# An interaction tower for 512 rows: the last two row groups turned together, class copies split, waits and dummy transposes on TensorE changed

## The chip, the cores and the metric

One core of a Trainium2 chip runs the whole kernel in one launch. Its engines are TensorE (PE; its weight loads are listed apart as PEld), VectorE (DVE), ScalarE (ACT), GpSimd (POOL) and SyncE (SP). The metric is the device time of one execution in microseconds (us). Timed executions give a median; one further execution was recorded by the profiler, and all rows below are of that one.

## The reference

For each of 512 samples 26 table rows are looked up, the dense row is put in front of them, all pairs of the 27 rows are multiplied, and a small network follows. Cut to what matters:

```python
e = jnp.stack([tbl_0[ids[:, 0]], ..., tbl_25[ids[:, 25]]], axis=1)          # 512 x 26 x 128
combined = jnp.concatenate([dense[:, None, :], e], axis=1)                  # 512 x 27 x 128
interactions = jnp.einsum('bfd,bgd->bfg', combined, combined)
z = jnp.concatenate([dense, interactions[:, iu0, iu1]], axis=1)             # upper triangle, 351 pairs
h = jnp.concatenate([z, dense], axis=1)                                     # 607
h = jnp.maximum(h @ W_top1 + b_top1, 0.0)                                   # 512
h = jnp.maximum(h @ W_top2 + b_top2, 0.0)                                   # 256
y = h @ W_top3                                                              # 512 x 1
```

The tables have 1000 to 125,000 rows; everything is in fp32.

## The kernel before, in words

All engines run at once, each through its own list of instructions, written out by hand, and they wait for each other by semaphores (`wait_ge`). The order of the work on an engine is the order in which its block issues it; no planner stands between.

**Table stage.** Ten small tables (`ONE_HOT`) are not gathered: SyncE loads them whole, in chunks of 128 rows (8 or 10 chunks a table, 90 in all). A chunk's rows that the samples want are picked by a matmul with a one-hot matrix 128 x 512. The chunk is split in a rounded high part (ScalarE, `split_hi`, L390) and the low rest (VectorE, `split_lo`, L487), so each chunk takes two matmuls, L258 and L259. VectorE makes the one-hot of 73 chunks (`make_hot`, L497), ScalarE those of the last one or two chunks of each table (L401, L407). VectorE goes table by table: the low part of a chunk, then its one-hot; for table 0 the first one-hots come first. The last low piece of a table holds all of ScalarE's chunks. TensorE waits in `hot_products` (L244) for the low part (L249) and for the one-hot (L252 or L256). Ahead of the last table's pieces VectorE adds the two dense weight blocks into `w1x` (L556), since the dense row stands in the input twice.

Products of two tables lie in neighbouring PSUM banks; when the second is done, ScalarE copies both into `feat` (`keep_classes`, L416, the copy is L420), 1024 elements per partition, the samples of all four tiles of 128. `hot_feat_ready` counts these copies: one for the dense row, then five.

**Gathers.** The other 16 tables are gathered by GpSimd, one indirect DMA per table and tile of 128 samples (L230, 64 in all, tile by tile), in four groups of four per tile. Group (t, g) is turned on TensorE by four transposes (`turn_rows`, L262) and copied to `feat` by ScalarE (`keep_rows`, L424). Two banks take turns, so a group waits for the copy of the group two before it. Where groups stand is written in `FIRST_FILL` (behind the products of a table), `MID_FILL` (between the two halves of the gram of tile 0) and `FILL`: for each tile t three lists, ahead of its pair transposes, behind them (and behind layer 3 of the tile before), and ahead of the next tile's gram, behind two blocks of layer 1.

**Gram and network.** For each tile TensorE makes the pair products in two halves of 64 samples (`gram_products`, L274; each of the 512 samples counts as two matmuls and two weight loads in the profile). The first half waits for the features. VectorE packs the pairs (`pack`: L507, L517), TensorE turns them (`turn_pairs`, L291), VectorE copies them back (`keep_pairs`, L524). Layer 1 has four blocks per tile, each a dense product (`layer1_dense`, L311) and three pair products (L320); layers 2 and 3 are L333 and L340. The order on TensorE in the loop over tiles (L364 to L376): two blocks of layer 1 of the tile before, a row list, half the gram, the other two blocks, the other half, layer 2, a row list, pair transposes, layer 3, a row list. For tile 0 the two dense products stand ahead of the pair transposes.

**Warm-up.** Ahead of all, TensorE transposes the identity matrix 24 times into `out_ps` (L347), with no use of the result.

Of the kernel before, what the change touches and what calls it, by code (L numbers as in the profile page):

```python
# [4 lines left out]
BATCH, DIM = 512, 128  # L5
TABLES = 26
FEATURES = TABLES + 1
P = 128
# [26 lines left out]


MID_FILL = [(1, 3)]
FILL = [([(2, 0)], [], []), ([(2, 1), (2, 2)], [(2, 3)], []), ([(3, 0), (3, 1)], [(3, 2)], [(3, 3)]), ([], [], [])]


WARM_UP = 24
GRAM_BLOCKS = [(0, 16), (16, 32)]


# [23 lines left out]
def dlrm_tower_kernel(nc, dense, ids, hot_ids, tables, w_dense, w_pairs, b1, w2, b2, w3, out):  # L68
# [3 lines left out]
    with ExitStack() as ctx:  # L72
# [92 lines left out]
        def dve_chunks(q):  # L165
            return chunks(q) - ACT_CHUNKS[q]
# [69 lines left out]
        def _(pe):  # L236
# [7 lines left out]
            def hot_products(q):  # L244
                if q >= 4 and q % 2 == 0:
                    pe.wait_ge(hot_feat_ready, 1 + (q - 2) // 2)
                for k in range(chunks(q)):
                    if k <= dve_chunks(q):
                        pe.wait_ge(lo_ready, pieces_before(q) + k + 1)  # L249
                    if k < dve_chunks(q):  # L250
                        at = dve_chunks_before(q) + k
                        pe.wait_ge(hot_ready, at + 1)  # L252
                        moving = hot[:, at % HOT_RING, :]
                    else:
                        at = act_chunks_before(q) + k - dve_chunks(q)
                        pe.wait_ge(act_hot_ready, at + 1)  # L256
                        moving = act_hot[:, at % ACT_RING, :]
                    nc.tensor.matmul(hot_ps[:, q % 4, :], table_hi[:, q % HI_RING, k, :], moving, start=k == 0, stop=False)  # L258
                    nc.tensor.matmul(hot_ps[:, q % 4, :], table_lo[:, q % LO_RING, k, :], moving,  # L259
                                     start=False, stop=k == chunks(q) - 1).then_inc(hot_used, 1)  # L260
# [13 lines left out]
            def gram_products(t, first, end):  # L274
                if first == 0:
                    pe.wait_ge(feat_ready, (t + 1) * NG)
                    if t == 0:
                        pe.wait_ge(hot_feat_ready, 1 + (NQ + 1) // 2)
                        pe.wait_ge(spare_zero, 1)
                    if t >= 1:  # L280
                        pe.wait_ge(gram_ready, t)
                for i in range(first, end):
                    for j in range(4):
                        b = t * P + 32 * j + i
                        last = nc.tensor.matmul(gram_ps[32 * j:32 * j + STAT, i, 0:MOVING],  # L285
                                                flat_feat[:, b * SLOTS:b * SLOTS + STAT], feat[:, b, 0:MOVING],
                                                start=True, stop=True)
                if end == P // 4:
                    last.then_inc(gram_done, 1)
# [9 lines left out]

            def layer1_dense(t, m):  # L300
                if t == 0 and m == 0:
                    pe.wait_ge(w1_in, 48)
                    pe.wait_ge(w1x_ready, 1)
                    pe.wait_ge(dense_t_ready, 1)
                if t >= 1 and m == 0:
                    pe.wait_ge(h2_odd, t)
                if t >= 1 and m == 1:
                    pe.wait_ge(h1_odd, 2 * t)
                if m >= 2:
                    pe.wait_ge(h1_odd if m % 2 else h1_even, 2 * t + 1)  # L310
                nc.tensor.matmul(h1_ps[m], w1x[:, m * P:(m + 1) * P], dense_t[:, t * P:(t + 1) * P],  # L311
                                 start=True, stop=False)
# [24 lines left out]
            def layer3(t):  # L337
# [3 lines left out]
                                            start=k == 0, stop=k == H2C - 1)  # L341
                last.then_inc(y_done, 1)

            def warm_up():
                pe.wait_ge(ident_ready, 1)
                for n in range(WARM_UP):
                    nc.tensor.transpose(out_ps[:, n % 4, :], ident[:, :], ident[:, :])  # L347

            warm_up()
            for q in range(NQ):  # L350
# [8 lines left out]
            turn_rows(FILL[0][0])  # L359
            layer1_dense(0, 0)  # L360
            layer1_dense(0, 1)
            turn_pairs(0)
            turn_rows(FILL[0][1])
            for t in range(1, TILES):  # L364
                layer1(t - 1, 0, with_dense=t > 1)
# [18 lines left out]
        def _(act):  # L384
# [31 lines left out]
            def keep_classes(q):  # L416

                act.wait_ge(hot_used, chunks_before(q + 1))
                first = q - q % 2
                nc.scalar.copy(feat[:, 0:BATCH, 1 + first:2 + q],  # L420
                               hot_ps[:, first % 4:q % 4 + 1, :].rearrange("d s b -> d b s")
                               ).then_inc(hot_feat_ready, 1)

            def keep_rows(groups):  # L424
                for t, g in groups:
# [55 lines left out]
        def _(dve):  # L481
# [69 lines left out]
                if piece >= 1:  # L551
                    make_hot(0, piece + 2, min(piece + 3, dve_chunks(0)))
            for q in range(1, NQ):
                if q == NQ - 1:
                    dve.wait_ge(w1_in, 48)
                    nc.vector.tensor_tensor(w1x[:, :], w1d[:, 0, :], w1d[:, 1, :], ALU.add).then_inc(w1x_ready, 1)  # L556
                for piece in range(len(pieces(q))):
                    split_lo(q, piece)
                    make_hot(q, piece, min(piece + 1, dve_chunks(q)))
            pack(0)  # L560
            keep_pairs(0)
            for t in range(1, TILES):
# [46 lines left out]
```

## Time and profile before

| what | us |
|---|---|
| timed executions, median of 3 (lowest, highest) | 112.88 (111.85, 113.15) |
| profiled execution, its own time | 111.03 |
| its span, first to last instruction | 109.2 |
| TensorE matmuls busy, 1516 | 99.6 |
| VectorE busy, 196 | 63.8 |
| ScalarE busy, 85 | 58.5 |
| GpSimd busy, 71 | 63.9 |

How to read it: an engine's busy time is an average over stages that differ. The table stage lies up to about 57 us; then come the four tiles. Busy time of matmuls includes the time in which one passes through the array behind another. "Issue" as the end of a wait means that the profile shows nothing that the engine waited for.

### The profile page before, as it was taken

How to read it: one execution, taken by the hardware profiler on the slowest of the kernel's cores; microseconds unless marked ns; L12 is line 12 of the kernel's file. 1: busy time of each engine (PE TensorE's matmuls, PEld its weight loads, DVE VectorE, ACT ScalarE, POOL GpSimd, SP SyncE). 2: the span in 40 equal slices, each digit the busy share in tenths (PEclk: the TensorE clock that was granted, in tenths of full speed). 3: DMA queues.
4: the chain of work that ended last, by engine and by line, in shares of the span. 5: the costliest groups of instructions: out<-in, count | busy, mean ns of one | idle time of the engine just before them, and what ended most of it. 6: DMA issues, size and time to landing. Idle time of an engine off the chain costs nothing.

```text
span 109.2 us, 3599 instructions
## 1 busy us (share of the span) xinstructions
PE 99.6 (91%) x1516; PEld 78.8 (72%) x1516; DVE 63.8 (58%) x196; ACT 58.5 (54%) x85; POOL 63.9 (58%) x71
## 2 busy tenths in 40 slices
PE   4999999999999999999987658999999997987992
PEld 4976457755777887867556547989888986976990
DVE  4098999999999999999920072017111721054111
ACT  4076698999999999999323221104601183110220
POOL 2777777777777776877777767777777200000000
PEclk9999999999999999999999999999999999999999
DMA  1599999667564999222122222222211200000000
GB/s 29 189 369 360 392 382 317 160 227 241 152 235 137 364 310 261 63 54 51 48 60 65 50 54 48 62 68 51 54 54 48 54 0 0 6 6 6 0 0 1
DMA packets 6350, 13.73 MB, mean 126 GB/s; under 512 B 1886, under 2 KB 3038, under 8 KB 6334
## 3 DMA queue, kind: packets, MB, share of 16 engines
q1 hardware_dynamic: 4286, 9.30, 25.2%
q0 software_dynamic: 2048, 4.20, 14.5%
q8 instruction: 12, 0.20, 0.7%
q14 instruction: 4, 0.03, 0.1%
HBM read 13.49 MB, written 0.00 MB: 124 GB/s over the span
## 4 chain that ended last, share of the span: by engine, by line
PE 85%; DVE 4%; DMA 4%; issue 4%; ACT 1%; SPq 0%; DVEq 0%
PE work_ps L258 23%; PE work_ps L259 19%; PE gram_ps L285 11%; PE work_ps L320 10%; PE work_ps L333 7%; PE rows_ps L271 6%; DMA hot_ids_sb<-hot_ids 4%; PE work_ps L311 4%; PE work_ps L340 2%; PE work_ps L296 2%; DVE hot L497 1%; DVE gram L507 1%; ACT feat L429 1%; DVE pairs L517 1%; DVE pairs_t L524 1%
## 5 line engine op out<-in xcount | busy, mean ns | idle before, releaser
L230 POOL DMA_INDIRECT rows<-tbl,ids_sb x64 | 63.1, 986 | 20.6 <-issue 19.2
L497 DVE TENSOR_SCALAR hot<-hot_ids_sb,row_no 128x512 fp32r<-128x512 int16 x73 | 36.4, 501 | 2.9 <-DMA hot_ids_sb<-hot_ids 2.9
L258 PE MATMUL work_ps<-hot,table_hi 128*128 128x512 f32 x73 | 31.5, 431 | 0.3 <-DVE table_lo L487 0.3
L259 PE MATMUL work_ps<-hot,table_lo 128*128 128x512 f32 x73 | 28.8, 394 | 0.0
L487 DVE TENSOR_TENSOR table_lo<-table,table_hi 128x128 fp32r<-128x128 f32 (+1 forms) x83 | 23.2, 289 | 0.5 <-ACT table_hi L390 0.5
L258 PEld LDWEIGHTS work_ps<-hot,table_hi 128*128 128x128 f32 x73 | 13.7, 187 | 12.1 <-issue 9.0
L285 PE MATMUL gram_ps<-feat 128*32 128x26 f32 x1024 | 12.9, 194 | 3.1 <-issue 1.9
L429 ACT COPY feat<-rows_ps 128x512 f32<-128x512 f32 x16 | 11.1, 718 | 7.8 <-PE rows_ps L271 7.8
L390 ACT CAST table_hi<-table 128x1280 fp32r<-128x1280 f32 (+2 forms) x11 | 11.7, 1062 | 6.2 <-DMA table<-tbl 6.2
L529 DVE TENSOR_SCALAR h<-work_ps,b_sb 128x128 f32<-128x128 f32 x8 | 2.8, 351 | 20.7 <-PE work_ps L320 20.7
L285 PEld LDWEIGHTS gram_ps<-feat 128*32 128x32 f32 x1024 | 10.9, 109 | 5.5 <-issue 3.4
L259 PEld LDWEIGHTS work_ps<-hot,table_lo 128*128 128x128 f32 x73 | 13.8, 189 | 1.3
L320 PE MATMUL work_ps<-pairs_t,w1p 117*128 117x128 f32 x96 | 13.3, 276 | 0.7 <-DVE pairs_t L524 0.7
L320 PEld LDWEIGHTS work_ps<-pairs_t,w1p 117*128 117x128 f32 x96 | 11.9, 191 | 0.8 <-DVE pairs_t L524 0.8
L401 ACT ACTIVATE distance<-hot_ids_sb,minus_row_no 128x512 f32<-128x512 int16 x17 | 12.3, 723 | 0.2
L507 DVE STREAM_TRANSPOSE gram<-gram_ps 128x416 f32<-128x416 f32 x8 | 4.9, 617 | 12.6 <-PE gram_ps L285 12.5
L407 ACT ACTIVATE act_hot<-distance 128x512 fp32r<-128x512 f32 x17 | 10.8, 633 | 0.5
L436 ACT ACTIVATE h<-work_ps,b_sb 128x128 f32<-128x128 f32 x8 | 2.9, 367 | 14.5 <-PE work_ps L320 14.5
L420 ACT COPY feat<-work_ps 128x1024 f32<-128x1024 f32 x5 | 7.5, 1508 | 3.7 <-PE work_ps L259 3.7
L271 PE MATMUL rows_ps<-ident,rows 128*128 128x128 f32 x64 | 9.3, 275 | 0.1
L333 PE MATMUL work_ps<-h,w_sb 128*128 128x128 f32 x64 | 8.4, 282 | 1.0 <-issue 1.0
L333 PEld LDWEIGHTS work_ps<-h,w_sb 128*128 128x128 f32 x64 | 7.6, 191 | 1.3 <-issue 1.2
(35 smaller groups left out, 71.4 us busy)
## 6 DMA issues: line engine op xcount, KB each, us to landing
table<-tbl SPq DMA_DIRECT2D x5, 640.0 KB, 4.4
table<-tbl SPq DMA_DIRECT2D x4, 512.0 KB, 8.6
rows<-tbl,ids_sb POOLq DMA_INDIRECT x64, 3.8
hot_ids_sb<-hot_ids SPq DMA_DIRECT2D x1, 768.0 KB, 10.4
w1p<-w_pairs SPq DMA_DIRECT2D x1, 702.0 KB
table<-tbl SPq DMA_DIRECT2D x2, 256.0 KB, 4.6
w1d<-w_dense SPq DMA_DIRECT2D x1, 512.0 KB
w_sb<-w SPq DMA_DIRECT2D x1, 512.0 KB, 8.7
```

The lines of the kernel that those rows point to most:

```text
L230: nc.gpsimd.indirect_dma_start(rows[:, t, c - GATHER0, :], None, tables[f - 1], bass.IndirectOffsetOnAxis(ap=ids_sb[:, t, f - 1:f], axis=0 ...
L258: nc.tensor.matmul(hot_ps[:, q % 4, :], table_hi[:, q % HI_RING, k, :], moving, start=k == 0, stop=False)
L259: nc.tensor.matmul(hot_ps[:, q % 4, :], table_lo[:, q % LO_RING, k, :], moving, start=False, stop=k == chunks(q) - 1).then_inc(hot_used, 1)
L271: last = nc.tensor.transpose(rows_ps[:, n % 2, s, :], rows[:, t, c - GATHER0, :], ident[:, :])
L285: last = nc.tensor.matmul(gram_ps[32 * j:32 * j + STAT, i, 0:MOVING], flat_feat[:, b * SLOTS:b * SLOTS + STAT], feat[:, b, 0:MOVING], star ...
L320: last = nc.tensor.matmul(h1_ps[m], w1p[:, n, m * P:(m + 1) * P], pairs_t[:, n, :], start=False, stop=n == PAIR_TILES - 1)
L333: last = nc.tensor.matmul(h2_ps[m], w2_sb[:, k, m * P:(m + 1) * P], h1[:, k, :], start=k == 0, stop=k == H1C - 1)
L390: nc.scalar.copy(table_hi[:, q % HI_RING, first:end, :], table[:, q % TABLE_RING, first:end, :]).then_inc(hi_ready, 1)
L401: nc.scalar.activation(distance[:, :], hot_ids_sb[:, q, :], ACT.Abs, bias=minus_row_no[:, counts.index(chunks(q)), k:k + 1]).then_inc(dist ...
L429: nc.scalar.copy(feat[:, t * P:(t + 1) * P, c0:c0 + k], rows_ps[:, n % 2, 0:k, :].rearrange("d s b -> d b s")).then_inc(feat_ready, 1)
L487: nc.vector.tensor_tensor(table_lo[:, q % LO_RING, first:end, :], table[:, q % TABLE_RING, first:end, :], table_hi[:, q % HI_RING, first:e ...
L497: nc.vector.tensor_scalar(hot[:, n % HOT_RING, :], hot_ids_sb[:, q, :], row_no[:, counts.index(chunks(q)), k:k + 1], None, ALU.is_equal).t ...
```

## The change

- The last two row groups of tile 3, (3,2) and (3,3), stand in one list, behind layer 3 of tile 1; the list ahead of the gram of tile 3 is empty.
- The class copy behind the last table becomes two: samples 0 to 127 (tile 0) first, then 128 to 511. The gram of tile 0 waits for the first; the gram of tile 1 and the first dense product wait for the second.
- TensorE waits for the low part only in table 0, and in each table once, for the last piece. VectorE makes the low part of a chunk ahead of its one-hot in tables 1 to 9.
- `w1x` is added behind all tables instead of ahead of the last one.
- The warm-up has 28 transposes; ten more stand ahead of the pair transposes of tile 0 and seven behind them (`keep_warm`).

```diff
-FILL = [..., ([(3, 0), (3, 1)], [(3, 2)], [(3, 3)]), ([], [], [])]
+FILL = [..., ([(3, 0), (3, 1)], [(3, 2), (3, 3)], []), ([], [], [])]
-WARM_UP = 24
+WARM_UP, WARM_PACK, WARM_PAIRS = 28, 10, 7
...
                 for k in range(chunks(q)):
-                    if k <= dve_chunks(q):
-                        pe.wait_ge(lo_ready, pieces_before(q) + k + 1)
                     if k < dve_chunks(q):
+                        if q == 0:
+                            pe.wait_ge(lo_ready, k + 1)
                         at = dve_chunks_before(q) + k
                         pe.wait_ge(hot_ready, at + 1)
                         moving = hot[:, at % HOT_RING, :]
                     else:
+                        if k == dve_chunks(q):
+                            pe.wait_ge(lo_ready, pieces_before(q) + k + 1)
...
                     if t >= 1:
                         pe.wait_ge(gram_ready, t)
+                    if t == 1:
+                        pe.wait_ge(hot_feat_ready, 2 + (NQ + 1) // 2)
...
             def layer1_dense(t, m):
                 if t == 0 and m == 0:
+                    pe.wait_ge(hot_feat_ready, 2 + (NQ + 1) // 2)
...
+            def keep_warm(count):
+                for n in range(count):
+                    nc.tensor.transpose(out_ps[:, n % 4, :], ident[:, :], ident[:, :])
+
             def warm_up():
                 pe.wait_ge(ident_ready, 1)
-                for n in range(WARM_UP):
-                    nc.tensor.transpose(out_ps[:, n % 4, :], ident[:, :], ident[:, :])
+                keep_warm(WARM_UP)
...
             layer1_dense(0, 0)
             layer1_dense(0, 1)
+            keep_warm(WARM_PACK)
             turn_pairs(0)
+            keep_warm(WARM_PAIRS)
...
-                nc.scalar.copy(feat[:, 0:BATCH, 1 + first:2 + q],
-                               hot_ps[:, first % 4:q % 4 + 1, :].rearrange("d s b -> d b s")
-                               ).then_inc(hot_feat_ready, 1)
+                for b0, b1 in [(0, P), (P, BATCH)] if q == NQ - 1 else [(0, BATCH)]:
+                    nc.scalar.copy(feat[:, b0:b1, 1 + first:2 + q],
+                                   hot_ps[:, first % 4:q % 4 + 1, b0:b1].rearrange("d s b -> d b s")
+                                   ).then_inc(hot_feat_ready, 1)
...
             for q in range(1, NQ):
-                if q == NQ - 1:
-                    dve.wait_ge(w1_in, 48)
-                    nc.vector.tensor_tensor(w1x[:, :], w1d[:, 0, :], w1d[:, 1, :], ALU.add).then_inc(w1x_ready, 1)
                 for piece in range(len(pieces(q))):
                     split_lo(q, piece)
                     make_hot(q, piece, min(piece + 1, dve_chunks(q)))
+            dve.wait_ge(w1_in, 48)
+            nc.vector.tensor_tensor(w1x[:, :], w1d[:, 0, :], w1d[:, 1, :], ALU.add).then_inc(w1x_ready, 1)
             pack(0)
```

## Rows read from the trace of the kernel before

**Rows 1.** The chain that ended last, share of the span by engine.
```profile
PE 85%; DVE 4%; DMA 4%; issue 4%; ACT 1%; SPq 0%; DVEq 0%
```
**Rows 2.** Table stage: us, busy PE PEld DVE ACT POOL, granted clock, DMA share, GB/s.
```profile
5.50:55.20 49.70, 49.39 (x210) 34.20 (x209) 49.19 (x157) 43.92 (x57) 38.37 (x38) 1.00 0.71 228
```
**Rows 3.** Timeline (start us, us, engine, line, operation), VectorE at the last table.
```profile
49.22 0.68 DVE L556 TENSOR_TENSOR w1x<-w1d 128x512 f32<-128x512 f32 x1
49.82 0.28 DVE L487 TENSOR_TENSOR table_lo<-table,table_hi 128x128 fp32r<-128x128 f32 x1
...
54.38 0.47 DVE L497 TENSOR_SCALAR hot<-hot_ids_sb,row_no 128x512 fp32r<-128x512 int16 x1
```
**Rows 4.** Timeline, TensorE's weight loads at the last table (idle before, releaser).
```profile
54.97 0.19 PEld L258 LDWEIGHTS work_ps<-hot,table_hi 128*128 128x128 f32 x1 [0.29 <-issue]
```
**Rows 5.** Timeline, from the last table product to the first gram burst.
```profile
56.66 1.09 ACT L420 COPY feat<-work_ps 128x1024 f32<-128x1024 f32 x1 [3.72 <-PE work_ps L259]
...
57.82 0.72 PEld L285 LDWEIGHTS gram_ps<-feat 128*32 128x32 f32 x71 [0.99 <-issue]
```
**Rows 6.** Groups of instructions by line: a ScalarE operation on 128 elements.
```profile
L436 ACT ACTIVATE h<-work_ps,b_sb 128x128 f32<-128x128 f32 x8 | 2.9, 367 | 14.5 <-PE work_ps L320 14.5
```
**Rows 7.** TensorE's pauses: timeline, busy time by stretch, instruction packets between them.
```profile
62.05 0.74 PE L285 MATMUL gram_ps<-feat 128*32 128x26 f32 x63 [1.00 <-issue]
...
98.93 1.16 PE L333 MATMUL work_ps<-h,w_sb 128*128 128x128 f32 x8 [0.99 <-issue]
...
62.05:98.92 36.87, 33.06 (x1016) 29.61 (x1015) 11.54 (x27) 9.21 (x19) 17.70 (x19) 1.00 0.15 39
58.44:62.05 3.61, 2.46 (x152) 1.91 (x139) 0.00 (x0) 0.72 (x1) 2.70 (x4) 1.00 0.24 59
95.64:98.92 3.28, 2.30 (x128) 2.07 (x127) 1.95 (x5) 0.37 (x1) 0.00 (x0) 1.00 0.02 5
...
q8 instruction: 8, 0.13, 1.4%
```
**Rows 8.** Busy time by stretch: four later blocks of TensorE's instructions.
```profile
58.96:62.28 3.32, 2.24 (x151) 1.79 (x141) 0.00 (x0) 0.72 (x1) 2.41 (x4) 1.00 0.21 49
77.10:80.36 3.26, 3.25 (x129) 3.03 (x130) 0.35 (x1) 1.16 (x3) 2.53 (x3) 1.00 0.25 65
80.36:84.30 3.94, 3.72 (x150) 3.25 (x141) 0.35 (x1) 0.37 (x1) 2.84 (x4) 1.00 0.20 54
95.73:100.34 4.61, 3.62 (x139) 3.27 (x138) 2.07 (x6) 0.37 (x1) 0.00 (x0) 1.00 0.03 7
```
**Rows 9.** Timeline at the last row groups and gathers; a stretch behind the gathers.
```profile
84.29 0.94 POOL L230 DMA_INDIRECT rows<-tbl,ids_sb  x1 [0.30 <-issue]
...
88.44 0.42 PEld L271 LDWEIGHTS rows_ps<-ident,rows 128*128 128x128 f32 x4 [0.22 <-issue]
...
92.11 1.18 PEld L285 LDWEIGHTS gram_ps<-feat 128*32 128x32 f32 x128 [1.03 <-ACT feat L429]
...
86.50:87.20 0.70, 0.70 (x9) 0.70 (x8) 0.70 (x3) 0.00 (x0) 0.00 (x0) 1.00 0.00 0
```
**Rows 10.** Timeline: packing of tile 3 and its pair transposes.
```profile
98.20 0.58 DVE L517 COPY pairs<-gram 128x169 f32<-128x169 f32 x2
...
99.81 0.40 PEld L296 LDWEIGHTS work_ps<-ident,pairs 128*117 128x117 f32 x3
```
**Rows 11.** Timeline: the warm-up, and the hole at tile 0's packing.
```profile
1.54 4.99 PEld L347 LDWEIGHTS work_ps<-ident 128*128 128x128 f32 x24 [1.54 <-POOL ident L223]
...
63.10 0.53 PEld L311 LDWEIGHTS work_ps<-dense_t,w1x 128*128 128x128 f32 x4
64.77 0.39 PEld L296 LDWEIGHTS work_ps<-ident,pairs 128*117 128x117 f32 x3 [1.14 <-DVE pairs L517]
65.39 0.56 DVE L524 COPY pairs_t<-work_ps 117x384 f32<-117x384 f32 x1 [0.68 <-PE work_ps L296]
66.00 1.42 PEld L320 LDWEIGHTS work_ps<-pairs_t,w1p 117*128 117x128 f32 x12 [0.85 <-DVE pairs_t L524]
```

More of the change, by code:

```diff
@@ L37 @@
 MID_FILL = [(1, 3)]
-FILL = [([(2, 0)], [], []), ([(2, 1), (2, 2)], [(2, 3)], []), ([(3, 0), (3, 1)], [(3, 2)], [(3, 3)]), ([], [], [])]
-WARM_UP = 24
+FILL = [([(2, 0)], [], []), ([(2, 1), (2, 2)], [(2, 3)], []), ([(3, 0), (3, 1)], [(3, 2), (3, 3)], []), ([], [], [])]
+WARM_UP, WARM_PACK, WARM_PAIRS = 28, 10, 7
 GRAM_BLOCKS = [(0, 16), (16, 32)]
```

## The prediction

> **What bounds the kernel now.** The chain that ended last comes first: TensorE holds 85% of it [rows 1]. The second view, busy time by stretch, says that the share hides two stages. In the table stage, 5.50 to 55.20, VectorE is busy for 49.19 of 49.70 us [rows 2], so VectorE sets its end, not TensorE, whose weight loads in the last table wait for each one-hot (0.29 us in front of the load at 54.97 [rows 4], and six such waits in a row). After that stage TensorE works alone on gram, layer 1 and layer 2, and what the kernel can win there are TensorE's holes. The timeline shows four: 0.99 us ahead of the first gram burst at 57.82 [rows 5], a pause named "issue" of 1.00 at 61.05 and another of 0.99 at 97.94 [rows 7], and 1.03 ahead of the gram burst at 92.11, which waits for a feature copy [rows 9]. A fifth, 63.63 to 66.00 with three transposes in it, is VectorE packing the pairs of tile 0 [rows 11].
>
> **The change part by part.** Times are against the profiled execution: span 109.2 us, 111.03 us with what lies around it. The median of the timed runs is 112.88, 1.85 above; the difference in us is carried over to it.
>
> *Dense weights summed behind the tables.* w1x (0.68 us) starts on VectorE at 49.22 and the next low part at 49.82 [rows 3]: its place costs the stage 0.60. It moves to VectorE's idle time after 55.18, seven us before TensorE's first read of w1x at 63.10 [rows 11], so there it costs nothing. If that cover were gone it would cost 0.68.
>
> *Fewer waits.* 73 chunks use a one-hot of VectorE; 66 lose their wait on the low part (table 0 keeps 7). VectorE makes the low part ahead of the one-hot, so no data comes earlier. The last one-hot ends at 54.38 + 0.47 = 54.85 and TensorE's load starts at 54.97, 0.12 later [rows 3, 4]; where one wait stands alone, the pairs copy ends at 65.95 and the load starts at 66.00, 0.05 later [rows 11]. VectorE being the bound, this counts once, at the end: 0.05. Bounds: 0, and 0.07. Together with w1x the stage ends 0.65 sooner (0.3 to 0.75).
>
> *Last class copies of tile 0 first.* One ScalarE copy of 1024 elements (1.09 us from 56.66) now stands ahead of the gram burst at 57.82, 0.07 after its end [rows 5]. Its first piece has 256 elements: 0.27 by proportion, and 0.47 on the line from 0.367 for 128 elements [rows 6] to 1.09 for 1024. I take 0.40: gram starts at 57.13, 0.69 sooner. Bounds 0.62 and 0.82; TensorE's loads are idle from 0.99 before 57.82 on [rows 5], which allows both. The second piece (0.7 to 0.9) ends near 58.0; its new readers, the dense product at 63.10 and gram of tile 1, come far later, and so does the row copy queued behind it.
>
> *Last two row groups together.* Group (3,3) is turned right behind (3,2) (loads 88.44 to 88.86 [rows 9]) instead of ahead of the last tile's gram. The four transposes are only moved. What goes is the wait of 1.03 us at 92.11 for their copy, which now runs beside two layer-1 blocks (1.8 us, the copy 0.71). A change of stage still costs some 0.2 on TensorE (0.22 ahead of 88.44 [rows 9]), so 0.85 goes (0.6 to 1.0). What is late next would be the gather of (3,3): its last issue is at 84.29, and no data moves after 86.5 [rows 9]. TensorE wants it at 88.86 less what was won before, about 0.9 by the sums here: 88.0. It is there, with about a microsecond to spare; past that the gather takes over as the bound.
>
> *More and new dummy transposes.* Ten stand between the dense products (loads end 63.63) and the pair transposes at 64.77, seven between those and layer 1 at 66.00 [rows 11]. At the rate of real transposes (four loads in 0.42 [rows 9]) they take 1.05 of 1.14 us and 0.74 of 0.84: nothing lost, 0.1 at worst. At the warm-up's rate (24 in 4.99 [rows 11], 0.21 each) they would overrun by 0.94 and 0.62. Four more in the warm-up take at most 0.85 and could delay the first product by 0.3, but TensorE waits for VectorE in the chunks after it: 0.
>
> *What the change does to the instruction stream.* Between the pauses at 61.05 and 97.94 TensorE ran 1016 matmuls and 1015 loads, and its instruction queue brought in eight packets [rows 7]; with the 17 instructions that I count there for second waits (one where two waits stand ahead of one matmul) that is 2048, eight blocks of 256. Both pauses thus sit at a block's end. Their blocks took 3.61 and 3.28 us from start to release [rows 7]: a block of gram alone is issued in 1.2 (128 loads from 92.11 [rows 9]), and TensorE then waits for the next. The change takes 66 waits out and puts 4 x 2 instructions in ahead of gram: block ends lie 58 instructions later there; with one added wait and 34 dummy instructions they lie 23 later from tile 1 on.
> - First pause: the new block starts at about 58.96, the next one is there 3.6 later at 62.56, and 68 instructions follow (0.32): gram ends at 62.88, not 62.60: 0.28 lost. (The stretch 58.96 to 62.28 took 3.32, of which 1.00 was pause [rows 8].)
> - Tile 2: the block 77.10 to 80.36 took 3.26 without a pause [rows 8] and now needs 3.6: 0.34 lost. Three other blocks give a net gain of 0.17 by the same step (most of it from 80.36 to 84.30, 3.94 [rows 8], which ends in a short pause today).
> - Second pause: the block end moves behind the pair transposes of tile 3. The block 95.73 to 100.34 took 4.61, 3.62 without its pause [rows 8], over 3.28: no pause. Layer 2 of tile 2 then ends 0.99 sooner, the packing ends at 98.78 and the pair transposes start at 98.84 instead of 99.81 [rows 10]: 0.95 won.
> So 0.45 lost and 0.95 won; the bounds are 1.5 lost and nothing won (block time 3.94, as 80.36 to 84.30 took [rows 8], and a pause elsewhere), and nothing lost and 1.2 won.
>
> The Trainium skill (Runtime: NRT & Kernel Launch, Instruction fetch mechanics) also has 256-instruction blocks, but calls the cost of crossing one mostly hidden. The trace disagrees with the second part: 1.00 and 0.99 us of pause. By that sentence both terms would fall away and the sum would be 2.2.
>
> **Sum.** 0.65 + 0.69 + 0.85 + 0.95 - 0.45 = 2.69: 108.3 for a profiled execution, 110.2 for the median.
>
> **Rivals.**
> 1. *The pauses don't move with the count.* For: only two large ones are seen. Against: exactly eight packets between them. Then 0.65 + 0.69 + 0.85 = 2.2: 110.7.
> 2. *Block ends fall badly.* One miscounted wait per place moves them; at 3.94 a block, 1.5 is lost and the second pause returns: 112.88 - 2.2 + 1.5 = 112.2.
> 3. *The dummies overrun*, if transposes run at 0.21 there as in the warm-up. Against: the four at 88.44 take half that, at the same granted clock of 1.00. 0.94 + 0.62 given back: 111.7.
> 4. *The dummies win more.* The timed runs lie 0.8 to 2.1 us over the profiled one, whose granted clock is 1.00 in all rows shown (2.4 GHz). If a timed run falls to 1.2 GHz behind the hole at 63.63 to 66.00, layer 1 and gram behind it run at half speed for a while, and dummies in the hole may prevent it: up to the 1.85 by which the median is longer, 108.4. No row shows such a fall. The Trainium skill (TensorE: Matmul & The Clock Gate, Part 4) says that transposes don't count as busy time for the clock; by that nothing is won. The trace agrees so far: the 24 of the warm-up took 0.21 each, twice the later ones.
> 5. *Slower: the gather of (3,3) comes late.* TensorE's queue stands at that wait, ahead of layer 1 of tile 2, one us per us. Gram of tile 3 starts 2.4 after (3,3) is there (0.44, two layer-1 blocks, 0.2), and the second pause's 0.95 is won behind it, so the change is slower from a landing at 92.11 + 0.95 - 2.4 = 90.7 on, three us later than now. GpSimd issues every 1.24 us (0.94 and 0.30 idle [rows 9]); 0.05 more on each of its 64 would do it. Landing at 91.4: 113.6. Against: nothing on GpSimd is changed.
>
> **How the numbers follow.** Forecast as summed 0.55; rivals 1 to 5: 0.12, 0.11, 0.06, 0.11, 0.05. All bounds at once would give the forecast 109.1 and 112.9; several at once, 109.1 to 111.6. Rival 4 lies below and rivals 2 and 5 above: 108.6 to 111.9 leaves out half of rival 4 and most of 2 and 5. About 1% (1.1 us) is what a measurement tells from no change. Faster by over 1% (under 111.75): nearly all of the forecast, rivals 1 and 4, half of 3, little of 2: 0.79. Within 1%: 0.15. Slower: rival 5 and the end of 2: 0.06.
>
> **What would show it.** In the profile after: no w1x between low parts, and the last table product 0.65 sooner; two class copies at the end, the first near 0.40; gram's first burst under 0.15 after it; a pause of over 1.2 us late in tile 0's second burst; rows (3,2) and (3,3) as eight transposes, with no wait on ScalarE ahead of the last tile's gram; no pause in layer 2 of tile 2. I am wrong if the table stage ends as before (then VectorE isn't its bound), if a wait on the gather stands at (3,3), or if a pause of a microsecond appears in a new place.

## The result, and the profile after

The kernel after takes 107.95 us (median of 4 runs, 107.84 to 108.16); the kernel before, run beside it, 112.52 (median of 4 runs, 111.85 to 113.15). The ratio is 0.960, with a 95% interval of 0.953 to 0.966: faster, by more than forecast, and 0.65 below the range given.

The profiled execution after has a span of 106.2 us and takes 108.05; before it was 109.2 and 111.03. That is 2.98 sooner, where the terms summed to 2.69. So the steps inside the kernel came out nearly as summed; what failed is the way from the profiled execution to the median.

By TensorE's mean granted clock the timed runs of the kernel before fall into two groups, 1.00 and about 0.984, the second about a microsecond longer.

The chain that ended last, by engine, after (before: [rows 1]):

```profile
PE 93%; issue 2%; DVE 2%; POOL 1%; ACT 0%; POOLq 0%
```

TensorE's share went from 85 to 93%, and "issue" from 4 to 2%: the holes went, not the work.

The table stage by stretch after, columns as in [rows 2]:

```profile
5.50:54.21 48.71, 48.71 (x213) 34.74 (x211) 48.22 (x156) 43.95 (x57) 37.66 (x37) 1.00 0.72 231
```

VectorE is still busy for all but half a microsecond of it. The stage now ends 0.77 sooner, as the timeline after shows (answers to [rows 3 to 5]):

```profile
53.68 0.48 DVE L511 TENSOR_SCALAR hot<-hot_ids_sb,row_no 128x512 fp32r<-128x512 int16 x1
...
54.21 0.19 PEld L262 LDWEIGHTS work_ps<-hot,table_hi 128*128 128x128 f32 x1 [0.30 <-DVE hot L511]
...
54.41 0.68 DVE L572 TENSOR_TENSOR w1x<-w1d 128x512 f32<-128x512 f32 x1
...
55.24 0.19 PEld L263 LDWEIGHTS work_ps<-act_hot,table_lo 128*128 128x128 f32 x1
...
55.91 1.18 ACT L434 COPY feat<-work_ps 128x256 f32<-128x256 f32 x2 [2.66 <-PE work_ps L263]
56.37 1.05 PEld L291 LDWEIGHTS gram_ps<-feat 128*32 128x32 f32 x107 [0.30 <-issue]
```

w1x stands behind the tables. The last load of the stage is at 55.24. Before, it was this one:

```profile
56.01 0.19 PEld L259 LDWEIGHTS work_ps<-act_hot,table_lo 128*128 128x128 f32 x1
```

The two class copies stand as one group of 1.18 us from 55.91 (the first alone takes 0.39), and gram begins 0.46 behind that start, not 1.16 as before: the 256 elements of tile 0 release it. Together gram begins at 56.37 instead of 57.82.

The first pause, the hole at tile 0's packing, and layer 1 behind it, after ([rows 7, 11]):

```profile
60.75 0.39 PEld L291 LDWEIGHTS gram_ps<-feat 128*32 128x32 f32 x35 [1.08 <-issue]
...
61.53 1.27 DVE L521 STREAM_TRANSPOSE gram<-gram_ps 128x416 f32<-128x416 f32 x2 [6.44 <-PE gram_ps L291]
...
62.01 1.13 PEld L353 LDWEIGHTS work_ps<-ident 128*128 128x128 f32 x10
63.46 0.39 PEld L302 LDWEIGHTS work_ps<-ident,pairs 128*117 128x117 f32 x3 [0.32 <-DVE pairs L531]
63.78 0.80 PEld L353 LDWEIGHTS work_ps<-ident 128*128 128x128 f32 x7
...
64.70 1.41 PEld L327 LDWEIGHTS work_ps<-pairs_t,w1p 117*128 117x128 f32 x12
```

The pause comes 35 matrices before the end of the second burst, as counted (68 instructions forecast, 70 found); on the matmuls it is 0.97, on the weight loads, which the row shows, 1.08. The dummies fit: from the pair transposes to layer 1 it is 1.24, before 1.23.

The last row groups, gram of tile 3 and its pair transposes after ([rows 9, 10]):

```profile
86.91 0.92 PEld L275 LDWEIGHTS rows_ps<-ident,rows 128*128 128x128 f32 x8 [0.22 <-issue]
...
89.79 1.18 PEld L291 LDWEIGHTS gram_ps<-feat 128*32 128x32 f32 x128
...
94.41 1.86 PEld L340 LDWEIGHTS work_ps<-h,w_sb 128*128 128x128 f32 x16
96.46 0.28 PEld L302 LDWEIGHTS work_ps<-ident,pairs 128*117 128x117 f32 x2 [0.19 <-DVE pairs L531]
97.06 0.18 PEld L302 LDWEIGHTS work_ps<-ident,pairs 128*117 128x117 f32 x1 [0.31 <-issue]
97.36 0.30 PEld L347 LDWEIGHTS work_ps<-h,w_sb 128*1 128x1 f32 x4
```

Eight transposes stand in one piece, and gram starts without the 1.03 of before. Layer 2 runs through. The block end now falls between the second and the third pair transpose, and the pause there (0.31 on the loads) is what is left of the second one.

The gather of (3,3) has lost its spare time. Its last issue stands at 84.92 (before 84.29), and data still move after 86.5, where nothing moved before [rows 9] (stretch, columns as in [rows 2]):

```profile
86.50:87.00 0.50, 0.50 (x5) 0.25 (x4) 0.50 (x1) 0.50 (x1) 0.00 (x0) 1.00 0.51 131
```

In a second profiled execution of the same kernel (e5 below) TensorE waits for it, and the rest of the second pause stands in the gram of tile 3 instead of the pair transposes:

```profile
86.47 0.42 PEld L275 LDWEIGHTS rows_ps<-ident,rows 128*128 128x128 f32 x4 [0.23 <-issue]
87.22 0.42 PEld L275 LDWEIGHTS rows_ps<-ident,rows 128*128 128x128 f32 x4 [0.33 <-DMA rows<-tbl,ids_sb]
...
93.37 1.02 PEld L291 LDWEIGHTS gram_ps<-feat 128*32 128x32 f32 x109 [0.32 <-issue]
...
96.47 0.49 PEld L302 LDWEIGHTS work_ps<-ident,pairs 128*117 128x117 f32 x3 [0.19 <-DVE pairs L531]
```

### The profile page after: what moved, and what is told of

Same layout as the page of the kernel before. It is cut to its first block, busy times and chain, and to the rows that moved or that the text cites. A ratio compares the mean times of both kernels' runs of the same rounds, so it can differ in the third digit from the quotient of the medians.

```text
span 106.2 us, 3580 instructions
## 1 busy us (share of the span) xinstructions
PE 100.9 (95%) x1537; PEld 81.3 (77%) x1537; DVE 63.9 (60%) x196; ACT 58.5 (55%) x86; POOL 64.5 (61%) x71
## 3 DMA queue, kind: packets, MB, share of 16 engines
q0 software_dynamic: 2048, 4.20, 14.9%
## 4 chain that ended last, share of the span: by engine, by line
PE 93%; issue 2%; DVE 2%; POOL 1%; ACT 0%; POOLq 0%
PE work_ps L262 23%; PE work_ps L263 20%; PE gram_ps L291 12%; PE work_ps L327 10%; PE work_ps L340 7%; PE rows_ps L275 7%; PE work_ps L353 6%; PE work_ps L318 4%; PE work_ps L302 2%; PE work_ps L347 2%; DVE gram L521 1%; DVE pairs L531 1%; PE rows_ps L242 0%; DVE h L550 0%; POOL ident L224 0%
## 5 line engine op out<-in xcount | busy, mean ns | idle before, releaser
L353 PE MATMUL work_ps<-ident 128*128 128x128 f32 x45 | 8.0, 352 | 1.5 <-POOL ident L224 1.5
L434 ACT COPY feat<-work_ps 128x1024 f32<-128x1024 f32 (+2 forms) x6 | 7.6, 1292 | 2.7 <-PE work_ps L263 2.7
L353 PEld LDWEIGHTS work_ps<-ident 128*128 128x128 f32 x45 | 7.5, 190 | 1.5 <-POOL ident L224 1.5
```

## The experiments

**Where the difference between profile and median comes from.** First the kernel before once more, unchanged (no diff):

> The kernel of before, unchanged, to see its spread. Its timed runs took 111.85 to 113.15 us, the profiled one 111.03; the kernel with the change kept 107.84 to 108.16. Theory A (TensorE's clock falls to 1.2 GHz somewhere in the timed runs): the runs spread over more than 1 us, and the longer a run, the lower its mean granted clock, 0.99 and less for the longest. Theory B (the extra time is a wait, with the clock at full speed): the same spread with every run's clock at 1.00.

Measured: 111.78 (111.00 to 112.84, 12 runs) beside 111.49 (110.71 to 113.74, 23 runs) of the same kernel; ratio 1.004, 1.000 to 1.008. Of its 12 runs 8 are at 0.984 or 0.985 and average 112.12; the 4 at 1.00 average 111.28. Over the four sets of runs of the kernel before (72 runs, e1's own among them) 31 are low, and the low ones average 112.34 against 111.28: 1.06 more. And the medians of the sets, 111.5 to 111.8, lie about a microsecond below the 112.52 and 112.88 that stood beside the change: those came from four and three runs.

Then the dummies alone:

```diff
+            keep_warm(10)
             turn_pairs(0)
+            keep_warm(7)
```

> The kernel of before with the ten and seven dummy transposes around the pair transposes of tile 0, nothing else. Theory A (clock falls behind that hole, dummies hold it): the spread goes, all runs lie at 110.7 to 111.4, near the profiled 111.03, ratio about 0.988. Theory B: median 112.5 as before. By blocks of 256 instructions the block ends lie 34 instructions earlier from tile 1 on; the pause in layer 2 of tile 2 moves ahead of it and stays about 1 us, so no gain from that.

Measured: 111.33 (110.69 to 113.02, 12 runs), ratio 0.999, 0.995 to 1.003. All 12 runs have the full clock, and average 111.43. So the dummies keep the clock up, but are worth too little in the median to be told from nothing here: full-clock runs scatter by up to 2 us of their own. In its profile a pause stands in layer 2 of tile 0, ahead of 75.24, where the kernel before has none (TensorE's weight loads):

```profile
73.26 0.97 PEld L333 LDWEIGHTS work_ps<-h,w_sb 128*128 128x128 f32 x8
75.24 0.97 PEld L333 LDWEIGHTS work_ps<-h,w_sb 128*128 128x128 f32 x8 [1.01 <-issue]
```

Thirty-four more instructions move a block's end there, and the pause in layer 2 of tile 2 is gone.

The kernel after without these dummies:

```diff
-WARM_UP, WARM_PACK, WARM_PAIRS = 28, 10, 7
+WARM_UP, WARM_PACK, WARM_PAIRS = 28, 0, 0
```

> The changed kernel without the ten and seven dummies in the hole of tile 0 (warm-up stays at 28). Theory A: a spread of about a microsecond comes back, median 108.7 to 109.5, a granted clock under 1.00 in the longer runs. Theory B: 107.5 to 108.0 with no spread. In a run with a full clock the block ends lie 34 instructions later from tile 1 on, the one in the pair transposes of tile 3 falls into layer 1 of tile 3: the pause of 0.49 there is gone, fastest run near 107.6.

Measured: 108.64 (108.12 to 110.45, 6 runs), ratio 0.972, 0.965 to 0.979. Three runs have the full clock (108.12, 108.15, 108.58), three don't (108.70, 110.08 and 110.45). At full clock these three are as fast as the kernel after: no gain of the dummies is seen but the clock.

The longer warm-up taken back, dummies kept:

```diff
-WARM_UP, WARM_PACK, WARM_PAIRS = 28, 10, 7
+WARM_UP, WARM_PACK, WARM_PAIRS = 24, 10, 7
```

> The changed kernel with 24 instead of 28 transposes in the warm-up. If the dummies in the hole are what holds the clock: 107.5 to 108.0, no spread; the block ends lie 8 instructions later, so the pause in the pair transposes of tile 3 (0.49) moves to layer 3 of tile 2 and 0.3 is won. If the longer warm-up is what took the spread away: a spread of a microsecond, median 108.7 or more.

Measured: 107.65 (107.31 to 108.52, 6 runs), ratio 0.967, 0.960 to 0.973, all at full clock. The four transposes in the warm-up are not what holds it.

The kernel after once more (no diff), to stand beside the next ones:

> The changed kernel, unchanged, on the chip of the three kernels sent with it: 107.8 to 108.2 us, all runs at a granted clock of 1.00; the kernel of before beside it at about 111.3 in runs with the full clock and 112.3 in those at 0.985.

Measured: 108.02 (107.64 to 109.10, 5 runs), all at full clock; ratio 0.971, 0.963 to 0.980, beside 111.74 (15 runs). This is a fairer size of the change than 0.960, since more runs of the kernel before stand behind it.

**Do the waits set where TensorE's instructions run out?** The 66 waits put back:

```diff
-                        if q == 0:
-                            pe.wait_ge(lo_ready, k + 1)
+                        pe.wait_ge(lo_ready, pieces_before(q) + k + 1)
```

> The changed kernel with TensorE's 66 waits on the low parts put back; they wait for nothing that isn't there. Theory A (blocks of 256 instructions): the block ends lie 66 instructions earlier, one block then holds nearly the whole second gram burst of tile 1 and another the whole first burst of tile 3. Pauses of about 1.8 us ahead of layer 2 of tile 0 and 2.0 ahead of the third block of layer 1 of tile 2, the pause in the pair transposes of tile 3 gone: 111.0 to 111.8, some 3.4 slower than the changed kernel. Theory B (a wait costs its own time alone): 107.9 to 108.2.

Measured: 110.06 (109.39 to 111.01, 5 runs), ratio 0.987, 0.978 to 0.996: 2.0 slower than the kernel after, though each wait is for something that VectorE has already done. Two pauses in its timeline:

```profile
72.11 0.41 PEld L339 LDWEIGHTS work_ps<-h,w_sb 128*128 128x128 f32 x3
73.48 1.53 PEld L339 LDWEIGHTS work_ps<-h,w_sb 128*128 128x128 f32 x13 [0.96 <-issue]
...
94.74 1.06 PEld L290 LDWEIGHTS gram_ps<-feat 128*32 128x32 f32 x115
96.55 0.21 PEld L290 LDWEIGHTS gram_ps<-feat 128*32 128x32 f32 x13 [0.74 <-issue]
```

So instructions that wait for nothing cost time by moving the block ends: of the 2.0, about 1.4 stand in these two pauses (0.96 that the kernel after doesn't have, and 0.74 where it has 0.31). Gram starts 0.35 later too (56.72, 56.37), which lies within the scatter of the table stage. The two stand 768 and 2048 instructions behind the first pause, three and eight blocks of 256. Layer 2 of tile 0 was named as a place, with 1.8 instead of 0.96; the pause that I expected ahead of the third block of layer 1 of tile 2 isn't there. The mechanism holds, and my list of places and sizes doesn't.

The reverse, the 66 waits taken out of the kernel before:

```diff
-                    if k <= dve_chunks(q):
-                        pe.wait_ge(lo_ready, pieces_before(q) + k + 1)
                     if k < dve_chunks(q):
+                        if q == 0:
+                            pe.wait_ge(lo_ready, k + 1)
...
+                        if k == dve_chunks(q):
+                            pe.wait_ge(lo_ready, pieces_before(q) + k + 1)
```

> The kernel of before without the 66 waits, nothing else. Theory A (blocks): block ends 66 instructions later; a pause of about 1.9 us in the first burst of tile 2 (a block of nearly a whole burst, ending behind it), no pause in layer 2 of tile 2: 0.7 to 1.3 us slower than before in runs with the full clock, 112.0 to 112.6. Theory B: 0.05 to 0.3 faster.

Measured: 110.82 (109.07 to 113.13, 5 runs) beside 111.74; its three runs at full clock average 110.26, those of the kernel before 111.12. Too few runs for a ratio, and two of the three (110.82 and 110.89, beside 109.07) lie within what the kernel before takes: they aren't slower, as forecast, and how much faster isn't told. In its timeline layer 2 of tile 2 runs through:

```profile
97.58 1.86 PEld L335 LDWEIGHTS work_ps<-h,w_sb 128*128 128x128 f32 x16
99.62 0.39 PEld L298 LDWEIGHTS work_ps<-ident,pairs 128*117 128x117 f32 x3 [0.19 <-DVE pairs L519]
```

and the pause that I expected in the first burst of tile 2 did not come. A count of 256 gives the place of a block's end, not whether TensorE has run dry when it gets there: in the kernel before, no pause named "issue" between the two large ones is over 0.26. That TensorE takes instructions in ahead while it works at slower ones (layer 1) would explain this, and is not shown.

The count itself can be read off the traces, which list TensorE's waits that are instructions of their own (`EVENT_SEMAPHORE`) beside its loads and matmuls. In the 14 profiles here 19 pauses named "issue" of 0.30 us or more on the loads follow the one in tile 0's second burst, and each stands a whole multiple of 256 instructions behind it. Of five shorter ones (0.25 to 0.30) two do and three don't. The waits of the table stage, before and after:

```profile
L252 PEldq EVENT_SEMAPHORE  x73: 51/51/51, 6.0 to 54.9; - x73
L254 PEldq EVENT_SEMAPHORE  x10: 51/51/51, 6.1 to 44.5; - x10
```

Taking out 66 waits took out 63 instructions, not 66.

**The parts one by one.** w1x alone behind the tables:

```diff
-                if q == NQ - 1:
-                    dve.wait_ge(w1_in, 48)
-                    nc.vector.tensor_tensor(w1x[:, :], ...)
...
+            dve.wait_ge(w1_in, 48)
+            nc.vector.tensor_tensor(w1x[:, :], ...)
             pack(0)
```

> The kernel of before with the dense weights summed behind the tables, nothing else; no instruction of TensorE moves. VectorE as the bound of the table stage: the last table product ends 0.6 us sooner, 110.7 in runs with the full clock. If TensorE set that end: no change, 111.3. The clock may fall in some runs as before, 1 us more.

Measured: 111.47 (110.35 to 112.26, 11 runs), ratio 0.998, 0.993 to 1.002; at full clock 111.18 beside 111.12. Nothing, though its profile has the last table load 0.58 sooner (55.43).

The class copy alone split:

```diff
-                nc.scalar.copy(feat[:, 0:BATCH, 1 + first:2 + q], ...)
+                for b0, b1 in [(0, P), (P, BATCH)] if q == NQ - 1 else [(0, BATCH)]:
+                    nc.scalar.copy(feat[:, b0:b1, 1 + first:2 + q], ...)
... (with the two waits on `hot_feat_ready` of the change)
```

> The kernel of before with the class copy behind the last table split, tile 0 first, nothing else (one wait more on TensorE). The first gram burst starts 0.69 us sooner, at 57.1. Theory A (gram of tile 0 is the chain, all of it arrives): 0.6 to 0.7 faster at the full clock, 110.5 to 110.7. Theory C (VectorE's packing starts on a grid that GpSimd's gathers set, one every 1.25 us, as the profiles suggest: its start lies 0.04 to 0.66 behind the last gram matmul in tiles 0 to 2 and always 0.04 in tile 3, where the gathers are over): part of it is lost there in a given run, anything from 0.1 to 0.9 arrives.

Measured: 111.65 (111.06 to 112.69, 12 runs), ratio 1.002, 0.998 to 1.006; at full clock 111.45 beside 111.38. Again nothing, though gram starts at 57.23 instead of 57.82. Tile 0's second burst and packing, in the timeline of the kernel with w1x alone moved:

```profile
61.45 0.96 PE L285 MATMUL gram_ps<-feat 128*32 128x26 f32 x63 [1.04 <-issue]
...
62.77 1.27 DVE L507 STREAM_TRANSPOSE gram<-gram_ps 128x416 f32<-128x416 f32 x2 [7.58 <-PE gram_ps L285]
```

and with the copy alone split:

```profile
61.72 0.74 PE L287 MATMUL gram_ps<-feat 128*32 128x26 f32 x63 [1.31 <-issue]
...
62.79 1.27 DVE L511 STREAM_TRANSPOSE gram<-gram_ps 128x416 f32<-128x416 f32 x2 [7.48 <-PE gram_ps L287]
```

In the kernel before the burst went on at 62.05 [rows 7], in its second profile (e1) at 61.55. Packing in these two:

```profile
62.83 1.27 DVE L507 STREAM_TRANSPOSE gram<-gram_ps 128x416 f32<-128x416 f32 x2 [7.64 <-PE gram_ps L285]
...
62.72 1.27 DVE L507 STREAM_TRANSPOSE gram<-gram_ps 128x416 f32<-128x416 f32 x2 [7.49 <-PE gram_ps L285]
```

So when packing begins, nothing is left of the 0.6 won at the start of gram (57.24 and 57.23). Which place takes it can't be told: the pause alone differs by half a microsecond between the two profiles of before, and packing starts 0.35 and 0.33 after the last matmul's end (62.42 and 62.46) here, 0.04 and 0.34 in those two.

The row groups alone:

```diff
-FILL = [..., ([(3, 0), (3, 1)], [(3, 2)], [(3, 3)]), ([], [], [])]
+FILL = [..., ([(3, 0), (3, 1)], [(3, 2), (3, 3)], []), ([], [], [])]
```

> The kernel of before with row groups (3,2) and (3,3) in one list, nothing else; no block end moves behind it. The wait of 1.03 us ahead of the gram of tile 3 goes: 0.8 to 0.9 faster at the full clock, 110.3 to 110.4, and no grid behind it, since the gathers are over. If the gather of (3,3) is late there: a wait at its transposes and less than 0.5 won.

Measured: 110.84 (109.59 to 111.38, 11 runs), ratio 0.991, 0.987 to 0.994; at full clock 110.40 beside 111.38. This part pays by itself, and by the forecast 0.85 or a little more. Its timeline:

```profile
88.46 0.85 PEld L271 LDWEIGHTS rows_ps<-ident,rows 128*128 128x128 f32 x8 [0.23 <-issue]
...
91.27 1.18 PEld L285 LDWEIGHTS gram_ps<-feat 128*32 128x32 f32 x128
...
98.61 0.97 PEld L333 LDWEIGHTS work_ps<-h,w_sb 128*128 128x128 f32 x8 [1.74 <-issue]
```

Gram of tile 3 is 0.84 sooner (92.11 before), with no wait on the gather. In this one execution the second pause takes 1.74 on the loads instead of 1.18 and eats most of it (layer 2 goes on at 98.61, before at 98.92); on average over the runs it does not.

**What holds packing back.** In tiles 0 to 2 VectorE's first transpose starts 0.04 to 0.66 after gram's last matmul, in tile 3 always 0.04 to 0.07; GpSimd's gathers run in the first three. So the kernel after with three gathers (numbers 44, 50 and 57) made to wait until VectorE has done that transpose. No computation is left out; the later gathers come late and make the kernel longer.

```diff
+PAUSES = {44: 1, 50: 2, 57: 3}
...
+                        if issued in PAUSES:
+                            pool.wait_ge(gram_ready, PAUSES[issued])
+                        issued += 1
```

> The changed kernel with GpSimd stopped around the packing of tiles 0, 1 and 2: its gathers 44, 50 and 57 wait until the gram of that tile has been read. The last gathers come some 8 us late, so the time is about 116 us; it is the start of the packing that counts. Theory C (the gathers hold up VectorE's start): it lies 0.04 to 0.07 behind the last gram matmul in all four tiles. Rival (the semaphore from TensorE comes late, or VectorE itself is slow to start): 0.3 or more in at least one of tiles 0 to 2, as in nine of the ten profiles so far.

Measured: 117.61, one run. In the kernel before, tile 1, gathers running:

```profile
71.64 1.46 PE L285 MATMUL gram_ps<-feat 128*32 128x26 f32 x103
...
73.75 1.27 DVE L507 STREAM_TRANSPOSE gram<-gram_ps 128x416 f32<-128x416 f32 x2 [2.02 <-PE gram_ps L285]
```

and with GpSimd waiting, tile 2:

```profile
82.24 0.50 PE L296 MATMUL gram_ps<-feat 128*32 128x26 f32 x35 [0.16 <-issue]
...
82.79 1.27 DVE L526 STREAM_TRANSPOSE gram<-gram_ps 128x416 f32<-128x416 f32 x2 [1.23 <-PE gram_ps L296]
...
84.33 0.94 POOL L236 DMA_INDIRECT rows<-tbl,ids_sb  x1 [2.95 <-DVE gram L526]
```

Gram's last matmul ends at 73.10 before, and the transpose starts 0.66 later; with GpSimd still it is 0.05, in tiles 0, 1 and 2 alike. In the kernel after, which is the same but for the three waits, it is 0.27, 0.35 and 0.07. So the gathers hold VectorE's transpose back. The other 13 profiles say more: of their 39 packings in tiles 0 to 2, the six that start while no gather runs on GpSimd follow gram at 0.04 to 0.05, the 33 that start during one at 0.07 to 0.66. So it goes with the gather's time on GpSimd; by what it holds VectorE back isn't shown.

The same run has the only stretch behind the warm-up that a profile shows at the lower clock (by stretch, TensorE alone: us, busy, granted clock, DMA share, GB/s):

```profile
87.00:89.90 2.90, 0.59 (x4) 1.00 0.22 64
89.90:94.00 4.10, 0.07 (x1) 0.50 0.18 51
94.00:100.10 6.10, 5.83 (x123) 0.50 0.00 0
```

TensorE stood idle for a late gather (0.59 of 2.90 us busy), the clock fell from 2.4 to 1.2 GHz, and it stayed there for six busy microseconds behind the idle time: six loads of layer 1 take 1.40 there (from 97.11) and 0.75 after it (from 100.67). This hole was paid for twice.

**Fewer dummies.**

```diff
-WARM_UP, WARM_PACK, WARM_PAIRS = 28, 10, 7
+WARM_UP, WARM_PACK, WARM_PAIRS = 24, 8, 5
```

> The changed kernel with 24 transposes in the warm-up and 8 and 5 in the hole of tile 0. 16 instructions fewer: the block end in the pair transposes of tile 3 moves into the first block of layer 1 of tile 3, and its pause (0.2 to 0.5) goes or is hidden: 107.4 to 107.8 if the clock holds in all runs. If 13 dummies are too few for the clock: some runs at 0.985 and 1 us more.

Measured: 108.08 (107.37 to 109.31, 6 runs), ratio 0.969, 0.964 to 0.975, all at full clock. Thirteen dummies hold the clock as seventeen do; that this is faster than the change can't be told. Ratios of 0.967 (warm-up of 24), 0.969 and 0.971 (the change again) overlap.

## Why the prediction was right and wrong

**The step that failed: "the difference in us is carried over to the median".** I took the 1.85 between the profiled execution (111.03) and the median of three (112.88) as a constant. After the change that difference is -0.10 (107.95 against 108.05). These 1.95 are nearly all of the 2.25 by which the forecast was too high; the terms make up 0.29. Three things were in the 1.85. The granted clock: 31 of 72 runs low at 1.06 each, 0.46 on average. The profiled execution, 0.25 under the mean of the full-clock runs. And, the most of it, three runs that lay about a microsecond above what 72 runs show. The clock of those three isn't on record; 111.85 to 113.15 is also what runs at the lower clock take (111.40 to 113.74), so how much of the 1.85 was the clock stays open.

**Rival 4** named the first of these: dummies in the hole hold the clock. Its mechanism is shown. All 38 runs of the kernels that have them (e2, e4, e5, e6, e12 and the change) are at 1.00; of the 117 without them 52 are not, and taking them out of the kernel after (e3) brings the low clock back. (e11 has them too; its clock fell behind another, longer hole.) On average the size was not 1.85 but about half a microsecond, and I gave the rival 0.11. Where in a timed run of the kernel before the clock falls is not shown, since no profile caught it; that filling this hole is enough is.

The Trainium skill (TensorE: Matmul & The Clock Gate, Part 4) says that a transpose doesn't count as busy TensorE in the same way for the clock; that is not borne out here. Thirteen transposes of 128 by 128 suffice in the hole, and the warm-up, which I read as agreeing, says the opposite. In e11 TensorE does nothing but transposes from 1.53 us on, and their pace doubles on the way (by stretch, weight loads alone):

```profile
2.00:4.00 2.00, 2.00 (x11) 1.00 0.48 102
4.80:5.80 1.00, 1.00 (x11) 1.00 1.10 373
```

From start to start this is 0.21 us, then 0.11. The first is the pace of e11's four row transposes at the granted clock of 0.50 (from 94.27), the second that of the four at 1.00 (from 89.31):

```profile
89.31 0.42 PEld L280 LDWEIGHTS rows_ps<-ident,rows 128*128 128x128 f32 x4 [3.16 <-DMA rows<-tbl,ids_sb]
94.27 0.71 PEld L280 LDWEIGHTS rows_ps<-ident,rows 128*128 128x128 f32 x4 [4.54 <-DMA rows<-tbl,ids_sb]
```

So the 0.21 of the warm-up was the lower clock, 1.2 GHz, and transposes alone came before its rise to 2.4. The 1.00 beside the first stretch is no measurement, and neither is the same clock on which I set rival 3 aside: this trace has no record of the clock ahead of 4.59 us, and the views print 1.00 where there is none. Seven of the 14 profiles, the change's among them, have no clock record at all, so some of the timed runs at 1.00 may be such gaps too. If these come in both kinds of kernel alike, none of 38 against 52 of 117 still tells them apart.

Term by term, before to after in the two profiled executions:

| step | forecast | measured | from |
|---|---|---|---|
| table stage, w1x and waits | 0.65 | 0.77 | last table load 56.01, 55.24 |
| class copy | 0.69 | 0.68 | gram 57.82, 56.37, less the 0.77 |
| first pause and other blocks | -0.45 | 0.08 | rows (3,2) 88.44, 86.91: 1.53, less 1.45 |
| row groups | 0.85 | 0.79 | gram of tile 3 92.11, 89.79: 2.32, less 1.53 |
| second pause | 0.95 | 0.66 | layer 3 100.34, 97.36: 2.98, less 2.32 |
| sum | 2.69 | 2.98 | |

- Table stage, copy and row groups came out at their sizes. One execution is no measure of the first, since the last table load scatters by half a microsecond: with w1x ahead of the last table it lies at 55.53 to 56.11 in six profiles, with w1x behind at 55.04 to 55.67 in eight. The means, 55.93 and 55.34, differ by 0.59, as forecast for w1x; the 0.05 of the waits can't be seen in this.
- The covers: w1x lies in VectorE's idle time, and the dummies fit (rival 3 is out). The gather of (3,3) was forecast with about a microsecond to spare and has none: 0.33 of wait in e5, a sign of being wrong that I had named. TensorE comes there 1.53 sooner instead of 0.9, and the last issue is later. Rival 5, a gather late enough to make the change slower, did not come.
- The blocks: the count of 256 put both pauses where they are found (35 matrices before the end of tile 0's second burst; the end of tile 3's packing). That the first costs 0.28 more was wrong: I priced the new block at 3.6 us, and the pause stayed at 0.97 (1.00 before). The loss of 0.34 in tile 2 did not show either. Rival 1 is out, since both pauses moved with the count, and rival 2, since neither grew. But e6 and e7 show how lucky that step was: the pauses moved with the count in e6 too, and in each of the two a place that I forecast had no pause.
- The second pause: the end falls inside the pair transposes of tile 3, not behind them, so 0.29 of the 0.95 stayed (99.81 less 98.84, of which the forecast made 0.95, is 0.97). The count was off by three: the 66 waits were 63 instructions, so that block ends lie 55 later where I had 58 (the 70 instructions instead of 68 above) and about 20 where I had 23. In e5 a pause of the same size stands one block earlier, and none there; which block end shows one differs between executions.
- The 256-instruction blocks of the Trainium skill (Runtime: NRT & Kernel Launch, Instruction fetch mechanics) fit all 19 pauses of 0.30 us and more that are counted above; its "mostly hidden" does not: 66 idle waits cost 2.0 us (e6).

That each term has its place in the profile doesn't make it worth its size alone. At full clock the parts by themselves give 0.1 lost (w1x), 0.1 lost (copy), 0.2 lost (dummies), 1.0 won (rows) and 0.9 won (waits, three runs): 1.5 together, where the whole gives 3.2 (111.28 less the 108.09 that its 9 runs average). What w1x and copy win alone is gone when packing begins. For the rest e6 narrows it down: it is the whole change without the fewer waits, and at full clock it wins 1.1 (111.12 less 110.02), near the 0.6 to 0.7 of the other parts by themselves. So most of the difference is the waits', worth 1.8 in the whole (110.02 less 108.18) and 0.9 or less alone; that this is because they move every later block end is likely, and only argued.

## What to carry to other kernels

Sum the terms against the profiled execution, but ask of a distance between it and the median what it is made of, and how many runs stand behind it, before you carry it over. When TensorE runs many small matmuls, count its instructions, waits included: an instruction that waits for nothing can bring on a pause of up to a microsecond elsewhere, and an edit that wins at its place can lose it before the next stage. A hole on TensorE costs its length and may cost the clock behind it; dummy transposes there cost 0.2 us or less here. Where a view prints a clock of 1.00, see whether the pace of equal instructions bears it out. A part that wins time upstream eats the spare of a gather that it does not touch.

## What the runs showed of the hardware

- Thirteen to seventeen fp32 transposes in a hole of 2.4 us kept the granted clock at 1.00 in 38 of 38 runs; without them it averaged 0.968 to 0.985 in 52 of 117.
- Transposes alone preceded the rise of the clock in the warm-up: 11 in 2 us, then 11 in 1 us (e11).
- VectorE's transpose out of PSUM started up to 0.66 us after its input beside GpSimd's indirect gathers; with GpSimd still it was 0.05 (e11).
- The same program's pause varies between executions: 1.00 and 0.42 on the matmuls for the first one in two profiles of the kernel before.
- 19 of 19 pauses of 0.30 us and more behind the first one stand a whole multiple of 256 TensorE instructions behind it, waits of their own counted in.
